# A two-layer decoder on one core: block-wise signals, early expert matmuls, context keys spread by DMA, new step tables

### What does this kernel compute?

```python
x = x + L0_attn(ln(x))      # one softmax attention, scores 512 x 512, projection with bias
x = x + L0_xattn(ln(x))     # 16 heads of 8, keys and values from 77 context rows, masked
x = x + L0_ffn(ln(x))       # 8 experts of 256, softmax gate, top 2:
                            #   sum_e score_e * (relu(x W1_e + b1_e) W2_e + b2_e)
x = x + L1_attn(ln(x))      # retention: 16 heads, rotated q and k, decay mask,
                            #   divided by the sum of |qk|, RMS norm per head, times silu(gate)
x = x + L1_xattn(ln(x))     # 16 heads, 77 context rows (cut by length) and the 512 own rows as keys
x = x + L1_ffn(ln(x))       # h = x W1 + b1; relu(h + 0.1 * phase * w_imag * sin(theta + 0.1 h)) W2 + b2
```

### What does the change do?

The semaphore for normalised tokens counts each block of 128 tokens, and each transpose waits for its own block. The two loads of x are issued before the parameters, and GpSimd computes the first reciprocal deviations before its large memsets. The context keys are added in one operation per sequence into a new buffer `kctx`, from which four DMAs each write the diagonal blocks of `kbd`. The hidden matmuls of the first two experts are issued ahead of the transposed scores, which move from `begin` to the expert loop on all three engines. In the retention the sums over the tiles come one step later, and their evacuation with the next pair of heads; one multiplication on GpSimd waits for a later signal. All tables of step counts but TensorE's one-entry and ScalarE's opening are different.

```diff
@@ tables of step counts (three of 34 shown)
-    ("pe", 2, 0): (1, 0, 1, 1, 1, 2, 0, 0, 1, 1, 1, 1, 1, 1),
+    ("pe", 2, 0): (0, 1, 2, 1, 1, 1, 1, 1, 0, 2),
-    ("dve", 2, 0): (1, 1, 0, 0, 2, 1, 1, 1, 0, 1, 0, 3, 0, 1),
+    ("dve", 2, 0): (2, 2, 1, 1, 1, 0, 4),
-    ("act", 2, 0): (1, 0, 2, 0, 0, 3, 0, 0, 2, 1, 1, 1, 0, 1),
+    ("act", 2, 0): (1, 0, 1, 0, 1, 1, 1, 3, 1, 1, 1),
...
@@ TensorE
             def norm_T(l, b):
-                pe.wait_ge(xn_ready, l * B + b + 1)
...
                 for c in range(NC):
+                    pe.wait_ge(xn_ready, NC * (l * B + b) + c + 1)
                     mm = pe.transpose(t.ap[:, c * 128:(c + 1) * 128], xn[:, b, c, :], ident)
...
                     if s == 0:
-                        ready(("kc", tag, b))
+                        pe.wait_ge(kbd_in[b], 128 if tag == "e" else 64)
...
+            def hidden(e, b):
+                for hf in range(2):
+                    t = claim(pe, ("h", e, b, hf), ring[0])
+                    w = par_of("c_w1")[:, e * FE + hf * 128:e * FE + (hf + 1) * 128]
+                    pe.matmul(t.ap, w, xnT[:, b], start=True, stop=True).then_inc(t.filled, 1)
+
             def experts(b):
+                for e in range(HIDDEN_FIRST):
+                    hidden(e, b)
+                    yield
+                    if e == 0 and b >= 1:
+                        down(NE - 1, b - 1)
+                pe.wait_ge(score_ready, b + 1)
+                t = claim(pe, ("sT", b), ring[0])
+                for c in range(NC):
+                    mm = pe.transpose(t.ap[0:NE, c * 128:(c + 1) * 128], small[9][:, b, c], ident)
+                mm.then_inc(t.filled, 1)
+                yield
                 ready(("sT", b))
...
-                    for hf in range(2):
-                        t = claim(pe, ("h", e, b, hf), ring[0])
...
+                    if e + HIDDEN_FIRST < NE:
+                        hidden(e + HIDDEN_FIRST, b)
...
@@ retention, TensorE
-                    if g == 0 and j:
+                    if g == 1 and j:
                         far_sums(j - 1)
-                    if g in (1, 2) and j:
-                        near_sums(j - 1, ((0, 1), (2, 3))[g - 1])
+                    if g in (2, 3) and j:
+                        near_sums(j - 1, ((0, 1), (2, 3))[g - 2])
@@ VectorE
                 for c in range(NC):
-                    ins = v.tensor_scalar(xn[:, b, c], X[:, b, c], mv[:, b, c, 0:1], rstd[:, b, c:c + 1],
-                                          ALU.subtract, ALU.mult)
-                ins.then_inc(xn_ready, 1)
+                    v.tensor_scalar(xn[:, b, c], X[:, b, c], mv[:, b, c, 0:1], rstd[:, b, c:c + 1],
+                                    ALU.subtract, ALU.mult).then_inc(xn_ready, 1)
...
-                for g in range(G):
-                    r = slice(32 * g, 32 * g + 32)
-                    ins = v.tensor_tensor(kbd[r, b, :, g * KC:(g + 1) * KC],
-                                          t.ap[r, 0:SL * KC].rearrange("p (s k) -> p s k", s=SL),
-                                          kadd[r, b].unsqueeze(1).to_broadcast([32, SL, KC]), ALU.add)
-                ins.then_inc(t.drained, 1)
+                v.tensor_tensor(kctx[:, b], t.ap[:, 0:SL * KC].rearrange("p (s k) -> p s k", s=SL),
+                                kadd[:, b].unsqueeze(1).to_broadcast([128, SL, KC]), ALU.add).then_inc(t.drained, 1)
@@ ScalarE, experts
                 for e in range(NE):
+                    if e == HIDDEN_FIRST:
+                        t = full(("sT", b))
+                        a.activation(s32[:, b], t.ap[0:NE], ACT.Identity)
+                        a.activation(s16[0:NE, b], t.ap[0:NE], ACT.Identity).then_inc(hi16_ready, 1)
+                        yield
@@ ScalarE, retention
+                    if g == 0 and j >= 2:
+                        evac(("nt", (j - 2) % SL, (j - 2) // SL), oT[:, (j - 2) // SL, (j - 2) % SL])
...
-                    if n % 4 == 3 and n >= 7:
-                        i = n // 4 - 1
-                        evac(("nt", i % SL, i // SL), oT[:, i // SL, i % SL])
@@ GpSimd
+            for b in range(B):
+                norm(0, b)
+            pool.wait_ge(xn_ready, NC * B)
             link(p.memset(kbd[:, :, :, :].rearrange("p b s k -> p (b s k)"), 0.0))
...
-                pool.wait_ge(num_ready, b + 1)
+                pool.wait_ge(rms_ready, b + 1)
@@ SyncE
                 sp.dma_start(X[:, b], x[b].rearrange("(c p) d -> p c d", p=128)).then_inc(x_in[b], 16)
-                if b == 0:
-                    load_chunk(0)
+            load_chunk(0)
...
+                    for g in range(G):
+                        r = slice(32 * g, 32 * g + 32)
+                        sp.dma_start(kbd[r, b, :, g * KC:(g + 1) * KC], kctx[r, b]).then_inc(kbd_in[b], 16)
```

More of the change, by code:

```diff
@@ L90 @@
     ("pe", "open"): (0,),
[13 rows of a table removed]
[L104 to L108, removed]
-    ("dve", 2, 0): (1, 1, 0, 0, 2, 1, 1, 1, 0, 1, 0, 3, 0, 1),
-    ("dve", 2, 1): (0, 0, 1, 2, 1, 1, 1, 1, 0, 0, 2, 3, 0, 0, 1, 1),
-    ("dve", 3, 0): (1, 1, 1, 0, 0, 2, 1, 1, 1, 0, 3, 0, 1, 3, 1),
-    ("dve", 3, 1): (0, 0, 0, 0, 3, 2, 2, 1, 4, 0, 6, 1, 1, 2, 2, 3),
@@ L113 @@
-    ("dve", 4, 0): (0, 0, 1, 2, 0, 2, 1, 1, 1, 1, 1, 0, 0, 0, 3, 1, 0, 2, 2),
[13 rows of a table added]
+    ("dve", "open"): (0, 1, 0, 1, 0, 1),
+    ("dve", 0, 0): (2, 0, 1, 0, 0, 2),
+    ("dve", 0, 1): (1, 2, 0, 0, 0, 0, 1, 3),
+    ("dve", 1, 0): (2, 1, 0, 2, 0, 0, 0, 1, 0, 0, 0, 2, 0, 1),
+    ("dve", 1, 1): (0, 0, 0, 2, 4, 1, 0, 0, 4),
+    ("dve", 2, 0): (2, 2, 1, 1, 1, 0, 4),
+    ("dve", 2, 1): (6, 1, 0, 3, 0, 2, 1, 0, 1, 1, 1),
+    ("dve", 3, 0): (1, 0, 0, 1, 1, 0, 0, 2, 1, 2, 3, 0, 0, 3, 0, 1),
+    ("dve", 3, 1): (0, 0, 0, 0, 3, 2, 2, 2, 0, 3, 6, 2, 0, 2, 2, 2, 1),
@@ L114 @@
+    ("dve", 4, 0): (0, 0, 0, 3, 0, 1, 1, 2, 1, 1, 1, 0, 0, 0, 3, 1, 0, 4),
     ("dve", 4, 1): (
-        0, 0, 0, 0, 0, 0, 0, 0, 0, 0, 0, 0, 0, 1, 1, 0, 3, 0, 1, 0, 1, 0, 1, 1, 0, 0, 0, 0, 0, 0, 0, 1, 0,
-        0, 0, 0, 3, 0, 0, 0, 1),
-    ("dve", "close"): (0, 0, 4, 1, 0, 2, 1, 0, 0, 0, 2, 0, 0, 2, 1, 0, 1),
+        0, 0, 0, 0, 0, 0, 1, 0, 0, 0, 0, 0, 0, 0, 1, 0, 1, 2, 0, 1, 0, 2, 0, 0, 0, 0, 1, 0, 0, 0, 0, 0, 0,
+        0, 0, 0, 4, 0, 0, 0, 1),
+    ("dve", "close"): (0, 0, 4, 0, 1, 0, 0, 0, 0, 3, 0, 1, 3, 0, 1, 1),
@@ L118 @@
     ("act", "open"): (0, 0, 0, 0, 0, 0, 6),
[L119 to L122, removed]
-    ("act", 2, 0): (1, 0, 2, 0, 0, 3, 0, 0, 2, 1, 1, 1, 0, 1),
[L124 to L127, removed]
+    ("act", 0, 0): (2, 0, 1, 1, 0, 0, 1),
@@ L128 @@
+    ("act", 0, 1): (0, 1, 1, 1, 0, 2, 1, 0, 1),
+    ("act", 1, 0): (5, 1, 1, 1, 0, 1),
+    ("act", 1, 1): (1, 0, 0, 5, 1, 1, 1, 2),
+    ("act", 2, 0): (1, 0, 1, 0, 1, 1, 1, 3, 1, 1, 1),
+    ("act", 2, 1): (1, 0, 2, 1, 1, 2, 1, 0, 1, 2, 1, 2, 2),
+    ("act", 3, 0): (1, 0, 2, 0, 0, 2, 0, 2, 0, 4, 0, 1, 1, 1, 0, 2),
+    ("act", 3, 1): (1, 0, 1, 1, 1, 5, 0, 2, 0, 5, 0, 3, 0, 7, 0, 1, 1),
+    ("act", 4, 0): (0, 1, 0, 2, 0, 0, 2, 1, 0, 0, 3, 0, 1, 2, 1, 1, 0, 2, 1, 1),
     ("act", 4, 1): (
-        0, 0, 0, 0, 0, 0, 0, 0, 0, 1, 0, 0, 0, 1, 2, 0, 3, 0, 0, 0, 1, 0, 0, 0, 1, 0, 0, 0, 0, 0, 0, 0, 0,
@@ L130 @@
-        0, 0, 1, 0, 1, 0, 2),
-    ("act", "close"): (0, 1, 0, 2, 0, 0, 1, 4, 1, 1, 0, 4),
+        0, 0, 0, 0, 0, 0, 0, 1, 0, 0, 0, 1, 0, 0, 2, 0, 1, 2, 0, 0, 1, 0, 0, 0, 1, 0, 0, 0, 0, 0, 0, 0, 0,
+        0, 0, 0, 0, 3),
+    ("act", "close"): (1, 1, 1, 0, 1, 0, 1, 1, 0, 4, 3, 0, 1),
 }
@@ L191, in decoder @@
         kbd = sb("kbd", [128, B, SL, G * KC], F16)
+        kctx = sb("kctx", [128, B, SL, KC], F16)
         kadd = sb("kadd", [128, B, KC], F32)
@@ L299, in decoder @@
         kw_in = [sem(f"kw_in{n}") for n in range(KR)]
+        kbd_in = [sem(f"kbd_in{b}") for b in range(B)]
         ones_ready = sem("ones_ready")
@@ L360, in shift_step @@
             return 0 if tag == "b" else 8
+        HIDDEN_FIRST = 2
         MIX_AT = (2, 4, 6, 7)
@@ L617, in begin @@
                     token_major(("lg", b), xnT[:, b], par_of("c_wg"), NE)
[L618 to L624, removed]
                     yield
@@ L762, in experts @@
                               stop=True).then_inc(t.filled, 1)
-                    for hf in range(2):
-                        t = claim(pe, ("h", e, b, hf), ring[0])
-                        w = par_of("c_w1")[:, e * FE + hf * 128:e * FE + (hf + 1) * 128]
-                        pe.matmul(t.ap, w, xnT[:, b], start=True, stop=True).then_inc(t.filled, 1)
+                    if e + HIDDEN_FIRST < NE:
+                        hidden(e + HIDDEN_FIRST, b)
                     yield
@@ L769, in experts @@
                         down(e - 1, b)
-                    elif b >= 1:
-                        down(NE - 1, b - 1)
                     yield
@@ L954, in context_rows @@
                 t = full(("kc", tag, b))
-                for g in range(G):
-                    r = slice(32 * g, 32 * g + 32)
```

(32 more changed lines are left out.)

### What did one profiled run look like?

How to read it: one execution, slowest core, us unless ns; L and a number is a source line. 1 busy time by engine, 2 the same in 40 slices (tenths; PEclk the granted TensorE clock), 3 DMA queues, 4 the chain that set the end, 5 groups by cost and what they waited for, 6 DMA issues and landing times.

```text
span 466.6 us, 7318 instructions
## 1 busy us (share of the span) xinstructions
PE 392.0 (84%) x2796; PEld 206.8 (44%) x2796; DVE 297.9 (64%) x696; ACT 237.4 (51%) x344; POOL 42.1 (9%) x51
## 2 busy tenths in 40 slices
PE   2979578877999999889875887778999999999756
PEld 1566232434767666656553443412333233422326
DVE  4366634553694552557459559689779999825745
ACT  1414237442434335354763472554775665588745
POOL 7702200010000100000001200102000000010020
PEclk9999859976999999989999799989999999999959
DMA  7700000000000001200100010000000000000001
GB/s 257 302 2 0 0 1 1 1 0 1 1 1 0 1 1 40 86 1 1 36 14 1 1 35 10 4 1 0 13 13 11 4 9 1 0 1 1 2 0 45
DMA packets 6823, 10.53 MB, mean 23 GB/s; under 512 B 1515, under 2 KB 5765, under 8 KB 6405
## 3 DMA queue, kind: packets, MB, share of 16 engines
q1 hardware_dynamic: 6789, 10.07, 6.3%
HBM read 7.45 MB, written 0.52 MB: 17 GB/s over the span
## 4 chain that ended last, share of the span: by engine, by line
PE 38%; DVE 13%; ACT 6%; issue 4%; POOL 0%; DVEq 0%; ACTq 0%
PE one L529 8%; PE pair L509 6%; DVE Mn L973 5%; PE one L500 4%; PE one L802 3%; PE one L427 2%; DVE big L1270 2%; ACT PT L1369 2%; PE one L815 2%; PE one L432 2%; PE one L498 1%; PE one L443 1%; PE one L818 1%; PE one L745 1%; PE one L785 1%
## 5 line engine op out<-in xcount | busy, mean ns | idle before, releaser
L1392 ACT ACTIVATE big<-pair 128x1024 f32<-128x1024 f32 (+1 forms) x96 | 95.3, 1021 | 48.1 <-PE pair L509 47.4
L973 DVE TENSOR_REDUCE Mn<-one 128x1 f32<-128x512 f32 x128 | 80.7, 682 | 11.9 <-PE one L500 11.8
L529 PE MATMUL one<-big,vst 128*32 128x512 f32 (+1 forms) x384 | 53.5, 633 | 1.6 <-ACT PT L1369 1.6
L500 PE MATMUL one<-kw,qst 128*128 128x512 f16 x128 | 42.9, 384 | 7.9 <-DVE Mn L973 7.2
L509 PE MATMUL pair<-qst,kw 128*128 128x512 f16 x128 | 37.3, 381 | 1.0 <-DVE qst L985 0.6
L1573 ACT ACTIVATE big<-big 128x512 f32<-128x512 f32 x32 | 20.2, 630 | 35.3 <-DVE big L1270 32.3
L745 PEld LDWEIGHTS one<-params,big 128*128 128x128 f32 x256 | 30.6, 192 | 4.1 <-issue 3.8
L1270 DVE TENSOR_TENSOR big<-one,params 128x512 f32<-128x512 f32 x32 | 21.7, 684 | 16.6 <-PE one L785 16.3
L745 PE MATMUL one<-params,big 128*128 128x128 f32 x256 | 31.3, 275 | 0.0
L427 PE MATMUL one<-xnT,params 128*128 128x512 f32 x48 | 27.8, 699 | 1.6 <-ACT xnT L1369 1.6
L1615 POOL TENSOR_SCALAR veps<-mv 128x4 f32<-128x4 f32 x12 | 3.2, 264 | 271.2 <-DVE mv L923 271.2
(11 more groups left out here) (271 smaller groups left out, 716.1 us busy)
## 6 DMA issues: line engine op xcount, KB each, us to landing
kw<-kst SPq DMA_DIRECT2D x64, 32.0 KB, 1.9
params<-par_dram SPq DMA_DIRECT2D x1, 1408.0 KB, 13.4
params<-par_dram SPq DMA_DIRECT2D x1, 1116.0 KB, 9.0
params<-par_dram SPq DMA_DIRECT2D x1, 1024.0 KB, 10.8
params<-par_dram SPq DMA_DIRECT2D x1, 904.0 KB, 4.6
halves<-half_dram SPq DMA_DIRECT2D x1, 800.0 KB, 6.9
params<-par_dram SPq DMA_DIRECT2D x1, 526.0 KB, 14.0
X<-x_dram SPq DMA_DIRECT2D x2, 256.0 KB, 3.6
```

The costliest lines, as they stand in the source:

```text
L500: pe.matmul(t.ap, q, kw[:, j % KR, g], start=True, stop=True).then_inc(t.filled, 1)
L529: mm = pe.matmul(t.ap[32 * g:32 * g + 32], window(vst[0:nk, b, k], 4 * g + s), big[0:nk, 2 * buf + g % 2], start=first, stop=last)
L973: v.tensor_reduce(dst, src, AX.X, ALU.max).then_inc(t.drained, 1)
L1392: a.activation(big[0:nk, 2 * buf:2 * buf + 2], t.wide[0:nk], ACT.Exp, scale=SCALE).then_inc(t.drained, 1)
```

### What were the times without the change?

| what | before |
|---|---|
| time, median of 3 (lowest to highest) | 465.75 us (465.73 to 467.76) |
| the profiled execution's own time, its span | 468.72 us, 466.6 us |
| TensorE busy (PE) | 392.0 us (84%) |
| VectorE busy (DVE) | 297.9 us (64%) |
| ScalarE busy (ACT) | 237.4 us (51%) |
| GpSimd busy (POOL) | 42.1 us (9%) |
| mean granted TensorE clock | 0.945 of full speed |

### What was expected?

The prediction took TensorE, busy 392 of 466.6 us, as the bound, with gains only in its waits at seams. Five terms summed to 10 to 11 us, less two for new tables: about 9 us, so 457.0 us, between 450.0 and 463.5 us.

### What happened to the run time?

Faster: a run takes 2.7% less time than it did.

| | before | after |
|---|---|---|
| time, median (lowest to highest), 4 runs each | 466.75 us (465.73 to 469.47) | 454.76 us (453.35 to 455.25) |
| ratio, 95% interval | | 0.9729 (0.9679 to 0.978) |
| profiled execution's own time, span | 468.72 us, 466.6 us | 453.35 us, 451.1 us |

A forecast was written before the change was run, and what follows sets the result against it.

The forecast's parts named there:

- the retention: Retention: later far sums and evacuations should take 1 to 2 of the 7.3 us TensorE waits for folded tiles.
- The experts: Experts' entry: four matmuls ahead of the scores fill a 2.20 us TensorE wait; fuller work keeps the clock up; 4 us together.
- Context keys: Context keys: two full-width additions, with spreading left to DMA, replace eight small ones and end a TensorE wait; about 1.6 us.
- Early load of x: Kernel start: second half of x arrives ahead of the first parameters, so its statistics don't hold up VectorE; about 1 us.
- Signals per block: Transposes of normalised tokens at four seams: a signal per block starts them about 0.8 us sooner; some 3 us in all.
- The tables: New step tables throughout: they move every order of issue, so part of the gain reappears as other waits; two us taken off.

### Why the prediction came close, and where it failed

Forecast were 457.0 us, 450.0 to 463.5 us, and faster; the time became 454.76 us. The total came out near by luck, through errors that offset each other. Five gains were added up, of 1 to 4 us each (together 10.6 to 11.6 us and not the 10 to 11 us that were written), and 2 us were taken off for the new step tables. The gain forecast for the experts became a loss, the retention brought far more than its term, the tables saved time beside the rest of the change where a loss was forecast, and one gain was not foreseen.

**The main cause: the retention.** 1 to 2 us were forecast from issuing the sums over the score tiles later; from its first scores to its last far sums (those over the folded tiles, the packed scores off the diagonal) the retention became 7.1 us shorter, 97.3 to 90.3 us. The step that failed named TensorE's waits for the folded tiles; these stayed nearly whole (7.3 to 6.4 us in all), though the longest, of 3.4 us, went. What went away is the wait of the far sums for ScalarE to evacuate the one PSUM tile that all these sums use: 4.1 us in six waits before, none after. With the old order alone put back it is 3.4 us again, a wait of 3.4 us for a folded tile returns, and the kernel takes 459.0 us. The new order brings its gain only with the retention's own six step tables: with those alone put back the kernel takes 460.6 us and the retention 96.9 us. Of these 6.6 us more, 3.0 us are slower matmuls; the granted clock falls to 0.50 around the first far sums. The main cause of the measured gain is thus the order of the retention's sums and its tables together, 4 to 6 us of the 12, and neither without the other.

**A term that was missing: GpSimd beside VectorE.** The prediction passed over the one changed wait on GpSimd, which delays a multiplication. Before, a VectorE operation on 128x64 took 1.24 and 1.22 us in the two sequences while GpSimd multiplied; now it takes 0.20 us. With that wait alone put back the kernel takes 456.8 us, 2.0 us more. The intervals of the two times overlap, but in the traces the score tiles on own keys behind the retention take 110.3 to 111.5 us in all three kernels with the old wait and 108.6 us in all five with the new one.

**The experts: forecast 4 us gained, found a loss.** The step was that four matmuls ahead of the scores fill a 2.20 us wait and keep the clock up. The wait was filled, the clock was not kept: TensorE had stood 1.93 us for normalised tokens 8 us earlier, and behind that the granted clock fell, to 0.50 from 94 us on, before the four matmuls were issued at 99.63 us. They took 3.78 us, where four of the same shape take 1.88 us at full clock; over the 14 us in which the experts begin the granted clock was 0.63, where it was 0.54 before. And at the later seams of the experts TensorE now waits 1.7, 1.3 and 1.1 us where the kernel before had expert matmuls to issue. With the expert code and its nine step tables put back the kernel takes 452.4 us, 2.4 us less than with the whole change, with intervals that overlap a little; which of the two costs the time stays open.

**Context keys: right.** 1.6 us were forecast from adding the context keys in one operation and spreading them by DMA. The additions went from 3.91 to 0.86 us, the 1.60 us wait behind them is gone, and the output projection of the first sequence began 2.5 us earlier (33.62 to 31.14 us), 2.1 us of it since the first self-attention scores. No run puts the old additions back alone, but between the first self-attention scores and the first context scores all six kernels with the new ones take 28.4 to 28.8 us, the two with the old ones 30.6 and 34.3 us.

**Early load of x: mechanism right, gain given back.** About 1 us was forecast. The first transposes began at 6.93 us and not 8.53 us, but the self-attention scores only 0.4 us earlier. The timelines of both kernels show why: first before, then after, where line 427 or 430 is the projection by features, line 432 or 435 that by tokens.

```profile
10.34 3.67 PE L427 MATMUL one<-xnT,params 128*128 128x512 f32 x4 [0.69 <-ACT xnT L1369]
13.84 1.05 PE L432 MATMUL one<-params,xnT 128*128 128x128 f32 x8
```
```profile
8.77 3.78 PE L430 MATMUL one<-xnT,params 128*128 128x512 f32 x4 [0.69 <-ACT xnT L1375]
12.35 1.91 PE L435 MATMUL one<-params,xnT 128*128 128x128 f32 x8
```

The same eight matmuls took 1.05 us from 13.84 us on, and 1.91 us when they came at 12.35 us: TensorE reached its full pace at about 14 us in both kernels, and what came sooner ran at half of it. The granted clock in the windows view reads 1.00 here, so the pace is read from the durations. The Trainium skill, TensorE: Matmul & The Clock Gate, Part 1, says that the slow clock is the default and that activity releases it. The durations agree in that the first matmuls were slow in both kernels; that TensorE began to work 1.6 us earlier did not bring its full pace earlier.

**Signals per block: right in kind, too large.** 0.8 us were forecast for each of four seams, some 3 us, from a signal after each block of 128 normalised tokens. From the start of the normalisation to the evacuation of the transposes it was 1.87 us and is 1.54 us at the experts, 2.32 us and 1.68 us at the last sublayer. The four seams gained 0.3 to 0.6 us each, 1.9 us together, as the transposes start early but still end with the last block.

**The tables: no loss but a partner.** Two us were taken off for the new order of issue. With 25 of the 34 changed tables put back the kernel takes 465.0 us; with those 25 tables alone, in the old code, 468.1 us. At one seam, from the first context scores to the first values, they save 3.5 to 3.7 us in either code, as VectorE takes row maxima there ahead of a normalisation; in the retention they pay only with the new order of the sums.

### What carries over to other kernels?

When several engines issue from fixed orders, a moved operation and the table that spaces the work around it are one change: neither half says what the whole brings, and a part that fills one gap may leave a later seam without work. Before issuing a matmul early into a PSUM tile that the engine ahead of it has yet to empty, look at who stands behind it in TensorE's order. And what a wait costs includes the slower matmuls after it.

### What did the runs show of the hardware?

- With GpSimd's old wait put back alone, a VectorE operation on 128x64 from and to SBUF took 1.25 us in place of 0.20 us when GpSimd multiplied two SBUF tensors beside it; it ended at 239.81 us, 0.05 us after GpSimd at 239.76 us, while in the changed kernel VectorE operations that read PSUM kept their time beside the same multiplication at 242.33 us (0.68 us at 242.16 us, 0.95 us at 242.76 us). The Trainium skill, SBUF — State Buffer, in SBUF: two separate sides, says that the two engines share a pair of ports and that, for the VectorE operations that need the pair, whichever instruction starts first holds it to its end while the other blocks. The trace agrees: VectorE's operation began 0.09 us after GpSimd's and ended just behind it.
- With the retention's six old tables TensorE's clock fell to half after a few short waits close together: the granted clock was 0.50 in the 6 us from 196 us on, behind waits of 1.38 and 0.48 us for folded tiles that ended at 193.2 and 194.4 us and one of 1.23 us that ended at 196.4 us. In the changed kernel waits of 1.37, 0.72 and 0.55 us at the same place left it at 1.00. Slower matmuls were 3.0 of the 6.6 us that the six old tables cost the retention.
